# A new order of the attention-window stages in a one-core decoder layer

## The diff under test

Only the table WINDOW_ORDER differs: the same 63 entries in another order, some with another lag (a stage that stands at the other end of a step now belongs to the step before or after). No instruction is added or removed. On TensorE the steady order of a step goes from

```diff
--- before.py
+++ after.py
@@ -157,14 +157,13 @@
 
 
 WINDOW_ORDER = (
-    ("wval", None, -1), ("wpt", 0, 1), ("wscale", 2, 1), ("wout", None, 2), ("wqk", 0, -2), ("wscore", 0, 0), ("wqn", 1, -1), ("wqkh", 0, -1),
-    ("wqkt", 0, -1), ("wrecip", 1, 1), ("wswap", (0, 0), -1), ("wres", None, 2), ("wadd", 1, -1), ("wscore", 1, 0), ("wsq", 0, -2), ("wptc", 1, 1),
-    ("wmax", 0, 0), ("wpt", 1, 1), ("wexp", 0, 0), ("wscale", 3, 1), ("wswap", (0, 1), -1), ("wmax", 1, 0), ("wqkl", 0, -1), ("wqkh", 1, -1),
-    ("wptc", 2, 1), ("wptc", 3, 1), ("wswap", (1, 0), -1), ("wpt", 2, 1), ("wswap", (1, 1), -1), ("wsum", 0, -2), ("wmax", 2, 0), ("wqkl", 1, -1),
-    ("chore_lo", None, 0), ("wexp", 1, 0), ("wrot", 0, -2), ("wrn", 0, -2), ("wscore", 2, 0), ("wscale", 0, 0), ("wscale", 1, 0), ("wqn", 0, -2),
-    ("wqkt", 1, -1), ("wscore", 3, 0), ("wpt", 3, 1), ("wrecip", 0, 0), ("wadd", 0, -2), ("woh", None, 1), ("chore", None, -1), ("wol", None, 1),
-    ("wtr", None, -2), ("wtrl", None, -2), ("wtrh", None, -2), ("wsq", 1, -2), ("wpv", 0, 1), ("wexp", 2, 0), ("wv", None, -2), ("wsum", 1, -2),
-    ("wexp", 3, 0), ("wrn", 1, -2), ("wmax", 3, 0), ("wpv", 1, 1), ("wrot", 1, -2), ("wqk", 1, -2), ("wptc", 0, 0),
+    ("wsum", 1, -1), ("wval", None, -1), ("wpt", 0, 1), ("wrot", 1, -1), ("woh", None, 2), ("wpt", 1, 1), ("wout", None, 2), ("wres", None, 2),
+    ("wqk", 0, -2), ("wadd", 1, -1), ("wexp", 2, 1), ("wrn", 0, -2), ("wrecip", 1, 1), ("wv", None, -1), ("wmax", 0, 0), ("wexp", 3, 1),
+    ("wscale", 0, 0), ("wscale", 1, 0), ("wptc", 0, 1), ("wptc", 1, 1), ("wsum", 0, -2), ("wqn", 0, -2), ("chore", None, -1),
+    ("wsq", 0, -2), ("wqkh", 0, -1), ("wswap", (0, 0), -1), ("wscore", 0, 0), ("wqkl", 0, -1), ("wswap", (0, 1), -1), ("wrn", 1, -2), ("wexp", 0, 0), ("wqkt", 0, -1), ("wqkh", 1, -1), ("wswap", (1, 0), -1),
+    ("wptc", 2, 1), ("wmax", 1, 0), ("wqkl", 1, -1), ("wswap", (1, 1), -1), ("wscore", 1, 0), ("wrot", 0, -2), ("wrecip", 0, 0), ("wqkt", 1, -1),
+    ("wexp", 1, 0), ("wptc", 3, 1), ("wadd", 0, -2), ("wpv", 0, 1), ("wpt", 2, 1), ("wmax", 2, 0), ("wpt", 3, 1), ("wqn", 1, -2),
+    ("wscale", 2, 0), ("wscale", 3, 0), ("wsq", 1, -2), ("chore_lo", None, 1), ("wscore", 2, 0), ("wtr", None, -2), ("wtrl", None, -2), ("wtrh", None, -2), ("wmax", 3, 0), ("wol", None, 1), ("wqk", 1, -2), ("wscore", 3, 0), ("wpv", 1, 1),
 )
 
 
```

## What the kernel has to compute

```python
def _layer(x, wqkv, qs, ksc, wo, lg, lb, w1, b1, w2, b2):      # 8 heads of 64, blocks of 128 tokens
    h = shift_token(x)
    q, k, v = jnp.split(h @ wqkv, 3, axis=-1)
    q = l2norm(q) * qs
    k = l2norm(k) * ksc
    q, k = rotary_xpos(q, k)
    x = x + local_attention(q, k, v) @ wo      # each block sees itself and the block before, causal
    h = layernorm(shift_token(x)) * lg + lb
    a, g = jnp.split(h @ w1 + b1, 2, axis=-1)
    return x + (a * jax.nn.gelu(g, approximate=False)) @ w2 + b2
...
x = _layernorm(x + _L0_attn_ref(x, ...))          # 16 heads of 16, full attention
x = _layernorm(x + _L0_xattn_ref(x, ctx, ctx, ...))
for l in range(2): y = _layer(y, ...)             # y starts as x
x = _layernorm(x + y)
```

## Where the time went without the edit

| | before |
|---|---|
| median of 3 executions | 2166.25 us (2160.07 to 2169.68) |
| the profiled execution | 2169.68 us, span 2167.9 us |
| TensorE (PE) busy | 2075.5 us, 96% of the span |
| VectorE (DVE) busy | 1674.0 us, 77% |
| ScalarE (ACT) busy | 1484.7 us, 68% |
| GpSimd (POOL) busy | 1345.5 us, 62% |
| TensorE's granted clock | 0.977 of full speed on average |
| chain that ended last | PE 89%, DVE 3%, POOL 2%, ACT 2%, SyncE's queue 2% |

### Profiler output for the unedited kernel

The page is one execution under the profiler, slowest core; times in us unless marked ns, Lnnn a source line. Parts: engine busy times, 40 slices in busy tenths (PEclk is TensorE's granted clock), DMA queues, the critical chain, the costliest instruction groups (busy, mean ns, idle before and its releaser), DMA issues.

```text
span 2167.9 us, 44568 instructions
## 1 busy us (share of the span) xinstructions
PE 2075.5 (96%) x13992; PEld 1474.3 (68%) x13992; DVE 1674.0 (77%) x3989; ACT 1484.7 (68%) x3418; POOL 1345.5 (62%) x1378
## 2 busy tenths in 40 slices
PE   4999999999999999979999998999899999989997
PEld 3544544444444444348888887888788989887887
DVE  5878788888888888658888886665478888875775
ACT  2388788888888888746777777454267777765443
POOL 2444455433445445478898886464478888875775
PEclk8799999999999999999999999999999999999999
DMA  4124333433333333436555554200245554551211
GB/s 132 59 91 125 104 111 101 135 107 111 117 111 116 121 121 116 133 94 149 111 120 111 110 118 108 64 25 1 61 104 119 114 120 106 115 113 44 64 59 44
DMA packets 191072, 216.13 MB, mean 100 GB/s; under 512 B 24128, under 2 KB 117056, under 8 KB 190848
## 3 DMA queue, kind: packets, MB, share of 16 engines
q1 hardware_dynamic: 188288, 204.90, 35.6%
q0 software_dynamic: 2560, 8.39, 1.1%
HBM read 47.14 MB, written 29.89 MB: 36 GB/s over the span
## 4 chain that ended last, share of the span: by engine, by line
PE 89%; DVE 3%; POOL 2%; ACT 2%; SPq 2%; issue 2%; DMA 1%; POOLq 0%; ACTq 0%; DVEq 0%
PE PS L492 15%; PE PS L493 13%; PE PS L494 13%; PE PS L611 11%; PE PS L595 11%; PE PS L580 7%; PE PS L680 5%; PE PS L704 5%; PE PS L689 4%; PE PS L664 2%; SPq L1465 1%; PE PS L587 1%; ACT PT L830 1%; PE PS L528 1%; PE PS L636 1%
## 5 line engine op out<-in xcount | busy, mean ns | idle before, releaser
L1005 DVE TENSOR_REDUCE MX<-PS 128x1 f32<-128x512 f32 x1024 | 641.7, 683 | 144.5 <-PE PS L580 137.4
L830 ACT ACTIVATE PT<-PS 128x512 f32<-128x512 f32 x1024 | 555.1, 603 | 124.6 <-PE PS L595 123.2
L595 PE MATMUL PS<-QS,KS 64*128 64x512 f32 x1024 | 385.3, 454 | 6.2 <-ACT PT L830 5.3
L580 PE MATMUL PS<-KS,QS 64*128 64x512 f32 x1024 | 361.3, 450 | 17.5 <-DMA KS<-HL 15.8
L595 PEld LDWEIGHTS PS<-QS,KS 64*128 64x128 f32 x1024 | 165.9, 184 | 269.2 <-issue 136.3
L1374 POOL TENSOR_TENSOR PB<-PB,RC 128x512 f32<-128x512 f32 (+1 forms) x256 | 267.6, 1055 | 56.8 <-DVE RC L1127 56.6
L611 PE MATMUL PS<-PT,VP 128*17 128x512 f32 x2048 | 269.5, 598 | 1.3 <-ACT OT L837 0.6
L891 ACT ACTIVATE PB<-PB,NMf 128x256 f32<-128x256 f32 (+1 forms) x512 | 245.3, 489 | 12.7 <-DVE NMf L1118 12.4
L1118 DVE CUSTOM_DVE_ANT_0 PB<-PS,mk 128x256 f32<-128x256 f32 (+1 forms) x512 | 178.3, 386 | 57.8 <-PE PS L680 51.6
L580 PEld LDWEIGHTS PS<-KS,QS 64*128 64x128 f32 x1024 | 172.7, 188 | 73.6 <-issue 41.4
L1354 POOL TENSOR_TENSOR RI<-RI,mhalf 128x8 f32<-128x8 f32 x128 | 212.6, 1661 | 10.7
(11 more groups left out here) (186 smaller groups left out, 5108.1 us busy)
## 6 DMA issues: line engine op xcount, KB each, us to landing
qT<-QN SPq DMA_DIRECT2D x384, 128.0 KB
kT<-kT SPq DMA_DIRECT2D x256, 128.0 KB
od<-OT SPq DMA_DIRECT2D x64, 256.0 KB, 2.6
QS<-HL SPq DMA_DIRECT2D x96, 128.0 KB
KS<-HL SPq DMA_DIRECT2D x96, 128.0 KB
QS<-HL SPq DMA_DIRECT2D x48, 256.0 KB
KS<-HL SPq DMA_DIRECT2D x48, 256.0 KB
OC<-od SPq DMA_DIRECT2D x32, 256.0 KB
```

Of the source, the lines that this page charges most:

```text
L580: pe.matmul(PS[:, bank, :], QS[rows, s, h // 2, qt * P:(qt + 1) * P], KS[rows, s, h // 2, :], start=True, stop=True).then_inc(fills("amax" ...
L595: pe.matmul(PS[:, bank, :], KS[rows, s, pair, kt * P:(kt + 1) * P], QS[rows, s, pair, :], start=True, stop=True).then_inc(fills("score", v ...
L830: act.activation(PT[:, kt % 2, 2 * i + half], PS[:, TURNS["score", vb, g, kt, half, i][0], :], ACT.Exp).then_inc(drains("score", vb, g, kt ...
L1005: dve.tensor_reduce(MX[:, vb % 2, h // 8, qt, c:c + 1], PS[:, TURNS["amax", vb, h, qt][0], :], AX, ALU.max).then_inc(drains("amax", vb, h, ...
```

## Measured

New time over old: 1.0104, so slower.

| | before | after |
|---|---|---|
| median | 2167.97 us (4 runs, 2160.07 to 2170.57) | 2189.57 us (4 runs, 2188.16 to 2189.7) |
| ratio | | 1.0104, 95% interval 1.0077 to 1.0132 |
| span of the profiled execution | 2167.9 us | 2187.2 us |
| PE busy | 2075.5 us, 96% | 2092.9 us, 96% |

The account below looks back on a forecast made before the run. The prediction took TensorE, without idle time in the steady attention stages, as the limit. It summed 2166 + 6 (switches) - 4 (DMA waits) - 3 (drains) = 2165, plus 3 for small new waits: 2168 us, range 2150 to 2194.

Parts of the forecast that it names:

- within 0.5%: Whole kernel: time stays within 0.5% of before, chance 0.49, against faster 0.22 and slower 0.29.
- TensorE is the limit in the steady windows: Two attention stages, steady part: no TensorE idle time from 1760 to 1820 us, so only closer-following matmuls could win.
- A switch between kinds of matmul costs 0.1 us, one more per window, +6 us: TensorE's window order: about one more switch per window at about 0.1 us, over 64 windows +6 us.
- The second key transpose moves ahead, so scores wait less for its DMA: Before wscore 0: the DMA swap gets more time, taking back 4 of 7.2 us waited in the run.
- The drains give back 3 us: Two drains into the MLP, idle 4.35 and 6.56 us: at most 3 us come back, the dependent chain staying as long.
- The way to slower: Loop through VectorE and GpSimd, almost no slack: 0.5 us lost in each of 64 windows makes 2198 us; slower 0.29.

## Review

### Why the prediction was half right

- **The main cause.** Before, the 32 value matmuls of a window (wpv 0 and wpv 1) ran on TensorE in one piece; the new order parts them into two runs of 16. Entering and leaving a run of value matmuls costs TensorE time that no wait shows, and with a second run a window took 12.29 us in place of 11.99. The 30 windows of each layer together took 15.0 us longer, of the 19.3 us by which the profiled execution grew.
- **The result.** The kernel took 2189.6 us where 2168 (2150 to 2194) was predicted with "within 0.5%" as the likeliest outcome. It became slower by 1.04%, beyond that. The range held the time; the central case didn't. That the range reached so far was luck: its upper end stood on a loop of waits through GpSimd, and no such wait stands in the steady windows.
- **TensorE is the limit in the steady windows.** Right: it has no idle time from 1760 to 1820 us before or after, and the loss came as matmuls that follow each other less closely.
- **A switch between kinds of matmul costs 0.1 us, one more per window, +6 us.** The right place, with a wrong account, and this is the step that failed. The forecast priced every switch alike, by the first projection behind another kind (0.34 us in place of 0.24). Parting the two projections wqk 1 and wval costs little: 2.90 us together, 1.50 and 1.40 us apart, or 1.50 and 1.49 in the half of the windows where the turning of x stands ahead. What costs is entering and leaving the value matmuls, whose weights are 64 columns wide between loads of 128: there the next load isn't started under the running matmul, and a gap of 0.17 us shows in the weight loads at one more place in every window. The four transposes of k ahead of the run take 0.54 us to the next start in place of 0.36, and two runs of 16 take 2.04 us in place of 1.90 for 32. 64 windows x 0.30 = 19 us is what the longer window would make if it held everywhere, about three times the 6 us that I had counted.
- **What shows it.** The kernel before, with one score group (wscore 3) moved between the two halves of the value matmuls, took 2191.85 us, ratio 1.0133, with the same third gap per window and hardly a wait on another engine (0.4 us in 280). Of its 0.37 us a window 0.08 belong to transposes that the move brought next to each other, and the rest to the split. With 128-column value matmuls (every second head left out) the gaps are gone and the steady part of the new order's cost falls from 15.0 to 7.3 us in 60 windows; so the width is about half of it, and the rest is not taken apart. The Trainium skill, in "TensorE: Matmul & The Clock Gate", section "Part 3: Packing small matmuls — row/col tiling", says that a weight load is pulled ahead of running matmuls when its row group doesn't conflict or it goes to the background weight buffer. Within a run of value matmuls the trace agrees: a matmul every 59 ns, with loads of 137 ns each. At the border between the two widths it shows the 0.17 us gap. All these loads fill 128 rows, so by that rule only the background buffer could let them go ahead; why a load isn't ahead at the border, no run here tells.
- **The second key transpose moves ahead, so scores wait less for its DMA.** Right: 7.2 us fell to 2.4 us in the run, where 4 us of gain were counted.
- **The drains give back 3 us.** Wrong, but small: from the start of the 28th wout to the MLP's first projection the two drains took 42.0 and 45.8 us before and 44.5 and 43.5 us after, together 0.2 us more. The gain in layer 1 was lost in layer 0. What I left out was the entries: +7.5 us in layer 0 and -3.7 us in layer 1. The first shows as a 5.8 us wait for the copy of V behind other casts; with those casts moved behind it the kernel took 2187.67 us, and another wait of 3.2 us had come in its place. What sets that entry stays open.
- **The way to slower: a loop wout, wres, wadd 1, wqn 1, wscale 2 and 3, wpt 3 with no slack, 2198 us.** The direction came true by another mechanism: in the steady stretch after, TensorE waits for no engine. Yet the loop is near: when wpv 0 was moved from ahead of wpt 2 to next to wpv 1, wres waited for wout, wqn 1 for wadd 1, and wpt 2 and 3 for GpSimd's scalings (8.0 us in 320), and the kernel took 2226.5 us. So in the new order wpv 0 stands where it costs the split, and hides a wait that would cost more.
- **What stays open.** With 128-column value matmuls the new order still costs 18.4 us, of which 7.3 are in the steady windows and 6.4 in the entry of layer 0. Part of the 7.3 can be waits of a projection for its bank, which show there; they weren't isolated. No run shows the changed kernel without the split and without the waits for GpSimd, so that the split is the main cause there rests on the distances between its matmuls and on the price of the same split in the kernel before.

### What to carry to other kernels

When TensorE has no idle time, a new order of the same matmuls is priced by the distance from the start of a group to the start of the next, not by waits or busy time: sum these distances by kind over the same windows of both kernels, and the kind that grew names the place. Keep matmuls whose weights fill only part of the array's columns in one run: here one more run of them cost 0.17 us at its entry from transposes and 0.15 us in the run and its exit. And before such groups are moved together, look at what they were covering: here the piece that cost 0.3 us a window stood in front of a wait, and without it a window took another 0.58 us.

### What the runs showed of the hardware

A switch between 128-column and 64-column weights left a gap of 0.17 us in the weight loads, at the entry from transposes and at every exit (22 to 24 times each in about 23 windows), and none was left when the value matmuls took 128 columns. At an entry from scores the view names no gap, but the distance was 0.56 us with 64 columns and 0.46 with 128. Switches between transposes, scores and projections, all with 128-column weights, showed no such gap in the weight loads; in the distances of starts some have a price all the same: four transposes took 0.36 us ahead of scores, 0.44 ahead of other transposes, 0.44 ahead of value matmuls of 128 columns and 0.54 ahead of those of 64.
